# Latent attention: the scores of both heads in one group and the value products of both heads in one group, once per step

## The chip, the cores and the metric

The kernel runs on one core of one Trainium2 chip. Its time is the device time of that core in microseconds; the median of three runs of the kernel before is 2063.57 us (2062.77 to 2064.23). The engines are named as in the profile: PE is TensorE (PEld its weight loads), DVE is VectorE, ACT is ScalarE, POOL is GpSimd and SP is SyncE, which here only issues DMAs.

## The reference

A small Perceiver block in three parts, each added to `x` (16 batches, 64 tokens, 512 features): a cross attention over 1601 context tokens, a latent self attention with 128 heads, and a feed-forward with emulated fp8 rounding. The change touches the second part alone:

```python
c_q, c_kv = x @ Wq_down, x @ Wkv_down            # latent size 64
q_c = (c_q @ Wq_up).reshape(b, s, 128, 4)        # 128 heads of 4
q_r = (x @ Wq_rope).reshape(b, s, 128, 64)       # the large product
k_c = (c_kv @ Wk_up).reshape(b, s, 128, 4)
v_c = (c_kv @ Wv_up).reshape(b, s, 128, 4)
k_r = x @ Wk_rope                                # shared by all heads
scores = (einsum('bqhd,bkhd->bhqk', q_c, k_c) + einsum('bqhd,bkd->bhqk', q_r, k_r)) / scale
out = einsum('bhqk,bkhd->bqhd', softmax(scores), v_c)
```

## The kernel before

The program has four stages, one after the other, with a barrier between them: cross attention, projections of the latent attention, the latent attention itself (`phase_latent_attention`, from line 373), and the feed-forward with the output projection.

The latent attention takes the 128 heads in 64 pairs; `q` counts the pairs and one `step` is given to each. All of it is float32, and a float32 matmul shows as two loads and two matmul records (a transpose as one of each). For one pair PE does:

- `rope(q, s, half)`: the product of the pair's slice of `Wq_rope` with the 1024 tokens, in two halves of 512, each into its own PSUM tensor `rope_ps` (L479, 8 records of 512 columns, 128 x 128 weights). DVE and ACT each copy one head's 64 rows of it to `qb` and `qa` (L564, L634).
- `score(q, s, h)`: for head `h`, 16 small matmuls, one per batch, 64 columns of weights and 64 moving columns, which alternate between the two 64-column sides of the array (L494, 32 records). Head 0 uses 68 rows, head 1 uses 128.
- the softmax: `row_max` (DVE L569), `shift` (DVE L574), `exp` (ACT L639).
- `turn(q, h)`: 4 transposes of the probabilities (L502); ACT copies head 0's result (L648), DVE head 1's (L596).
- `values(q, s, h)`: 4 matmuls with 18 columns of weights each, at the four 32-column places of the array (L512, 8 records); ACT copies the result (`take`, L643).
- `back(q, h)`: one transpose of that result (L519), after which DVE inverts the sums (L580) and writes the normalised output (L590, two instructions).

The order on each engine is written out by hand in that engine's `step`. A step of PE runs through two similar halves, one per head: `rope` half, `values` of pair q-2, `score` of pair q-1, `back` of pair q-2, and a `turn`. So a pair's rope product, its scores and its values are made in three successive steps. The loop holds two steps (`s` is 0 and 1), with the first two and the last two written out. SP's `load` fetches the weights slice `wslot` (256 KB) and the content rows of `qa`, `qb`, `ka`, `kb`, and POOL's `fill` copies the values into `vpair` (called `vslot` in the code).

Of the kernel before, what the change touches and what calls it, by code (L numbers as in the profile page):

```python
# [13 lines left out]
BATCH, SEQ, DM = 16, 64, 512  # L14
# [3 lines left out]
PAIRS = BATCH // 2  # L18
# [39 lines left out]
def wait_count(eng, sem, value):  # L58

    if isinstance(value, int) and value <= 0:  # L60
        return
    eng.wait_ge(sem, value)
# [310 lines left out]
def phase_latent_attention(nc, a, ident, qc_d, kc_d, t, heads_out, wdeq, ahead):  # L373

    with ExitStack() as c:
# [6 lines left out]
        q_rows = (t["qa"], t["qb"])  # L382
        k_rows = (t["ka"], t["kb"])
# [86 lines left out]
        @block.tensor  # L470
        def _(pe):
            def rope(q, s, half):

                if half == 0:
                    pe.wait_ge(w_loaded[s], 8 * (q - s) + 16)
                wait_count(pe, rope_act[half], q)
                wait_count(pe, rope_dve[half], q)
                for ch in range(DC):
                    last = nc.tensor.matmul(rope_ps[half][:], wslot[s][:, ch, :],  # L479
                                            xT[:, ch, half * 512:(half + 1) * 512],  # L480
                                            start=(ch == 0), stop=(ch == DC - 1))
                last.then_inc(rope_ready[half], 1)

            def score(q, s, h):
                if h == 0:
                    pe.wait_ge(c_loaded[s], 32 * (q - s) + 64)
                ready = rope_act if h == 0 else rope_dve
                for half in range(2):
                    pe.wait_ge(ready[half], q + 1)
                wait_count(pe, shifted[h], q)  # L490
                for b in range(BATCH):
                    tok = slice(b * SEQ, (b + 1) * SEQ)
                    rows = slice((b % 2) * SEQ, (b % 2 + 1) * SEQ)
                    last = nc.tensor.matmul(score_ps[h][rows, b // 2, :], q_rows[h][s][:, tok], k_rows[h][s][:, tok],  # L494
                                            start=True, stop=True)
                last.then_inc(scored[h], 1)

            def turn(q, h):
                pe.wait_ge(exped[h], q + 1)
                wait_count(pe, pt_ready[h], q)  # L500
                for j in range(4):
                    last = nc.tensor.transpose(tr_ps[h][:, j, :],  # L502
                                               probs[h][:, 2 * j:2 * j + 2, :].rearrange("p a k -> p (a k)"), ident[:])
                last.then_inc(turned[h], 1)

            def values(q, s, h):

                pe.wait_ge(v_set, 4 * q + 4)
                wait_count(pe, o_done[h], 2 * q)
                pe.wait_ge(pt_ready[h], q + 1)  # L510
                for j in range(4):
                    last = nc.tensor.matmul(out_ps[h][32 * j:32 * j + 18, 0:P], vslot[s][:, h, j, :],  # L512
                                            probsT[h][:, j, :], start=True, stop=True)
                last.then_inc(pv_ready[h], 1)

            def back(q, h):

                pe.wait_ge(outT_ready[h], q + 1)
                nc.tensor.transpose(out_ps[h][:, P:2 * P], aoutT[h][:], ident[:]).then_inc(back_ready[h], 1)  # L519

            def step(q, s, first=False, second=False, new=True, old=True):

                if new:
                    rope(q, s, 0)
                if not (first or second):
                    values(q - 2, s, 0)
                if not first and old:
                    score(q - 1, 1 - s, 0)
                if not (first or second):
                    back(q - 2, 0)  # L530
                    turn(q - 2, 1)
                if new:
                    rope(q, s, 1)
                if not (first or second):
                    values(q - 2, s, 1)
                if not first and old:
                    score(q - 1, 1 - s, 1)
                if not (first or second):
                    back(q - 2, 1)
                if not first and old:  # L540
                    turn(q - 1, 0)

            pe.wait_ge(out_cleared, 1)
            step(0, 0, first=True)
            step(1, 1, second=True)
            with pe.Fori(2, NPAIR - 1, 2) as q:
                for s in range(2):
                    step(q + s, s)
            step(NPAIR, 0, new=False)
            step(NPAIR + 1, 1, new=False, old=False)  # L550

        @block.vector
        def _(dve):
# [13 lines left out]
            def row_max(q, h):  # L567
                dve.wait_ge(scored[h], q + 1)
                v.tensor_reduce(rmax[h][:], score_ps[h][:], AX_X, ALU.max).then_inc(max_ready[h], 1)  # L569
# [8 lines left out]
            def inverse(q, h):  # L578
                dve.wait_ge(back_ready[h], q + 1)
                v.reciprocal(rinv[h][:], out_ps[h][:, P:2 * P].rearrange("p (j n) -> p j n", n=32)[:, :, 16:18]  # L580
                             ).then_inc(inv_ready[h], 1)
# [14 lines left out]
                v.tensor_copy(probsT[h][:], tr_ps[h][:]).then_inc(pt_ready[h], 1)  # L596

            def step(q, s, first=False, second=False, new=True, old=True):
                mid = not (first or second)
                if new:  # L600
                    rope_copy(q, s, 0)
                if not first and old:
                    row_max(q - 1, 0)
                if mid:
                    inverse(q - 2, 0)
                    output(q - 2, 0)
                if not first and old:
                    shift(q - 1, 0)
                if mid:
                    turned_copy(q - 2, 1)  # L610
                if new:
                    rope_copy(q, s, 1)
                if not first and old:
                    row_max(q - 1, 1)
                if mid:
                    inverse(q - 2, 1)
                    output(q - 2, 1)
                if not first and old:
                    shift(q - 1, 1)

            step(0, 0, first=True)
            step(1, 1, second=True)
# [7 lines left out]
        def _(act):  # L630
# [17 lines left out]
                nc.scalar.copy(probsT[h][:], tr_ps[h][:]).then_inc(pt_ready[h], 1)  # L648

            def step(q, s, first=False, second=False, new=True, old=True):  # L650
                if new:
                    rope_copy(q, s, 0)
                if not (first or second):
                    take(q - 2, 0)
                if not first and old:
                    exp(q - 1, 0)
                if new:
                    rope_copy(q, s, 1)
                if not (first or second):
                    take(q - 2, 1)  # L660
                if not first and old:
                    exp(q - 1, 1)
                    turned_copy(q - 1, 0)

            step(0, 0, first=True)
            step(1, 1, second=True)
# [893 lines left out]
```

## Time and profile before

| | |
|---|---|
| median of the runs | 2063.57 us |
| the profiled execution | 2063.7 us, its span 2062.1 us |
| PE busy over the span | 1911.2 us, 93% |
| DVE, ACT, POOL busy | 1366.3, 835.6, 686.7 us |
| latent attention, first PE matmul to the end of the last output | 1056.18 to 1783.79 us |
| its steady part, us 1102 to 1766 | PE 662.56 busy of 664.00, DVE 343.45, ACT 190.87, clock 1.00 |

The time of the runs lies about 1.5 us over the span, which is what the profile shows from the first to the last instruction. "Clock" is the share of full TensorE speed that was granted, so 1.00 means 2.4 GHz. PE is called busy while any matmul is modelled as in flight, so at 99.8% busy the small pauses between groups of matmuls don't show as idle; they have to be read from the starts of the groups. In a timeline row the first number is the start of the group's first instruction and the second runs to the modelled end of its last one, and groups overlap for that reason.

### The profile page before, as it was taken

The numbers are of one execution on the slowest core, as the hardware profiler recorded it, in microseconds if no ns is written. First come the engines' busy times: TensorE is split into PE (matmuls) and PEld (weight loads), VectorE is DVE, ScalarE is ACT, GpSimd is POOL, SyncE is SP. The second block draws the span as 40 slices with busy tenths as digits, with TensorE's granted clock in tenths as the row PEclk, the third lists the DMA queues.
The fourth block names the chain that finished last, engine by engine and source line by source line (L and its number), as shares of the span: only waits on it lengthen the run. The fifth ranks groups of instructions, "written<-read, shape, count | busy, mean of one in ns | idle before, by whom it ended". The sixth has DMA issues, their size and how long they took to land. (4 is left out here: it accounts for less than half of the span.)

```text
span 2062.1 us, 46173 instructions
## 1 busy us (share of the span) xinstructions
PE 1911.2 (93%) x16192; PEld 1180.0 (57%) x16192; DVE 1366.3 (66%) x2123; ACT 835.6 (41%) x1888; POOL 686.7 (33%) x670
## 2 busy tenths in 40 slices
PE   3899999999999999999799999999999999899998
PEld 3566666666666666666445555555555555445444
DVE  7788888888888888855435555555555545359874
ACT  5455555555555555555432222222222222232111
POOL 3666666666666666764200000000000000000000
PEclk9999999999999999999899999999999999899999
DMA  4333444343334434332151010010110110020000
GB/s 139 104 107 94 124 120 123 116 125 114 104 100 122 122 115 125 118 104 71 30 209 30 28 32 27 31 32 26 31 32 25 32 32 25 2 72 5 11 11 15
DMA packets 119337, 148.75 MB, mean 72 GB/s; under 512 B 49088, under 2 KB 81472, under 8 KB 119296
## 3 DMA queue, kind: packets, MB, share of 16 engines
q1 hardware_dynamic: 113152, 115.45, 19.3%
q0 software_dynamic: 6144, 32.79, 4.7%
q8 instruction: 20, 0.33, 0.1%
q14 instruction: 21, 0.17, 0.0%
HBM read 106.50 MB, written 35.40 MB: 69 GB/s over the span
## 5 line engine op out<-in xcount | busy, mean ns | idle before, releaser
L1476 ACT ACTIVATE probsT<-tring 128x512 f32<-128x512 f32 (+1 forms) x896 | 452.5, 573 | 383.3 <-PE tring L1331 383.3
L1412 DVE CUSTOM_DVE_ANT_0 shift<-scores,maskrow 128x1601 f32<-128x1601 f32 x256 | 466.7, 1823 | 190.3 <-PE scores L1318 190.3
L1217 POOL TENSOR_SCALAR shift<-shift,negmax 128x1601 f32<-128x1601 f32 x256 | 428.0, 1673 | 331.0 <-DVE negmax L1412 329.3
L479 PE MATMUL rope_ps<-xT,wslot 128*128 128x512 f32 x1024 | 462.8, 595 | 4.1 <-DMA wslot<-in_wq_rope 4.1
L1331 PE MATMUL tring<-ident,shift 128*128 128x128 f32 x3072 | 390.5, 277 | 0.0
L1331 PEld LDWEIGHTS tring<-ident,shift 128*128 128x128 f32 x3072 | 332.9, 141 | 69.9 <-issue 54.4
L479 PEld LDWEIGHTS rope_ps<-xT,wslot 128*128 128x128 f32 x1024 | 185.6, 191 | 191.0 <-issue 190.9
L1318 PE MATMUL scores<-kslot,qslot 96*128 96x512 bf16 (+1 forms) x1024 | 218.7, 336 | 75.3 <-DVE negmax L1412 69.0
L460 POOL COPY vpair<-vnat 64x32 f32 (+1 forms) x256 | 52.9, 207 | 699.8 <-PE out_ps L512 646.6
L1354 PE MATMUL opsum<-probsT,vslot 128*17 128x256 f32 (+1 forms) x3328 | 243.3, 381 | 4.4 <-ACT outslot L1488 1.6
L564 DVE COPY qb<-rope_ps 64x512 f32<-64x512 f32 x128 | 88.9, 695 | 235.3 <-PE rope_ps L479 235.3
L639 ACT ACTIVATE aprobs<-aprobs 128x512 f32<-128x512 f32 x128 | 80.6, 629 | 356.6 <-DVE aprobs L574 356.6
L1318 PEld LDWEIGHTS scores<-kslot,qslot 96*128 96x128 bf16 x1024 | 89.9, 98 | 151.6 <-DVE negmax L1412 78.9
L1354 PEld LDWEIGHTS opsum<-probsT,vslot 128*17 128x17 f32 (+1 forms) x3328 | 104.4, 97 | 114.5 <-issue 38.4
L569 DVE TENSOR_REDUCE rmax<-score_ps 128x8 f32<-128x512 f32 x128 | 88.5, 691 | 96.5 <-PE score_ps L494 96.5
L634 ACT COPY qa<-rope_ps 64x512 f32<-64x512 f32 x128 | 74.0, 578 | 161.4 <-PE rope_ps L479 161.4
L881 PE MATMUL up_ps<-w0T,rowT 128*128 128x512 f32 (+1 forms) x256 | 101.3, 542 | 2.7 <-ACT rowT L821 2.7
L891 PE MATMUL down_ps<-w1T,hT 128*128 128x512 f32 x224 | 99.3, 601 | 1.1 <-ACT hT L823 1.1
L574 DVE TENSOR_TENSOR aprobs<-score_ps,rmax 128x512 f32<-128x512 f32 x128 | 88.6, 692 | 4.0
L502 PE MATMUL tr_ps<-ident,aprobs 128*128 128x128 f32 x512 | 78.2, 276 | 0.0
L512 PEld LDWEIGHTS out_ps<-aprobsT,vpair 128*18 128x18 f32 x1024 | 17.4, 96 | 102.5 <-issue 79.7
L494 PE MATMUL score_ps<-ka,qa 68*64 68x64 f32 x2048 | 74.6, 226 | 0.0
(150 smaller groups left out, 2078.3 us busy)
## 6 DMA issues: line engine op xcount, KB each, us to landing
kparts_scratch<-kpart POOLq DMA_DIRECT2D x48, 400.2 KB, 4.4
kslot<-kparts_scratch SPq DMA_DIRECT2D x128, 150.1 KB
wslot<-in_wq_rope SPq DMA_DIRECT2D x64, 256.0 KB, 2.6
vslot<-in_ctx_v SPq DMA_DIRECT2D x128, 110.5 KB, 5.3
kfull<-in_ctx_kT POOLq DMA_DIRECT2D x16, 800.5 KB, 9.0
kslot<-kparts_scratch SPq DMA_DIRECT2D x128, 100.1 KB
wdeq_scratch<-wdone SPq DMA_DIRECT2D x28, 256.0 KB, 6.6
wslots<-wdeq_scratch SPq DMA_DIRECT2D x28, 256.0 KB, 5.6
```

Of the source, the lines that this page charges most:

```text
L479: last = nc.tensor.matmul(rope_ps[half][:], wslot[s][:, ch, :], xT[:, ch, half * 512:(half + 1) * 512], start=(ch == 0), stop=(ch == DC - 1))
L564: v.tensor_copy(q_rows[1][s][ROPE:, half * 512:(half + 1) * 512], rope_ps[half][ROPE:, :]).then_inc(rope_dve[half], 1)
L569: v.tensor_reduce(rmax[h][:], score_ps[h][:], AX_X, ALU.max).then_inc(max_ready[h], 1)
L574: v.tensor_tensor(probs[h][:], score_ps[h][:], rmax[h][:].rearrange("p (a o) -> p a o", o=1).to_broadcast([P, PAIRS, SEQ]), ALU.subtract). ...
L881: last = nc.tensor.matmul(up_ps[g][:, 0:hi - lo], rowT[:, i % 2, ch, :], w0T[:, ch, lo:hi], start=(ch == 0), stop=(ch == DC - 1))
L891: last = nc.tensor.matmul(down_ps[i % 2][:], hT[:, ch, :], w1T[:, ch, :], start=(ch == 0), stop=(ch == FC - 1))
L1217: g.tensor_scalar(shift[j][:, 0:CTX_LEN], shift[j][:, 0:CTX_LEN], -1.0, negmax[:, j:j + 1], ALU.mult, ALU.add).then_inc(moved, 1)
L1318: last = nc.tensor.matmul(sc_flat[:, lo:hi], qslot[s][:, h, :], kslot[s][:, lo:hi], start=True, stop=True)
L1331: last = nc.tensor.transpose(tring[:, ring_at(k + 1, chunk), q * P:(q + 1) * P], shift[j][:, at:at + P], ident[:])
L1354: last = nc.tensor.matmul(opsum[at:at + HD + 1, 0:2 * P], vslot[s][0:rows, tile, :], probsT[s][0:rows, tile, :], start=(tile < COL_TILES), ...
L1412: v.tensor_tensor_reduce(out=shift[j][:, 0:CTX_LEN], in0=sc_flat[:, 0:CTX_LEN], in1=maskrow[:], scale=-1.0, scalar=3.0e38, op0=ALU.add, op ...
L1476: a.activation(dst, src, ACT.Exp).then_inc(exped, 1)
```

## The change

`score` no longer takes one head. It runs first over batches 0 to 7 for head 0 and then head 1, then over batches 8 to 15 for both, and it waits for the rope copies of the second half only ahead of the second part. It is called for the pair of the same step, right after that pair's rope product, and the two `values` follow it, for the pair before. `turn` of head 1 moves from one step later to the same step as that of head 0. The orders of DVE and ACT follow.

```diff
-            def score(q, s, h):
-                if h == 0:
-                    pe.wait_ge(c_loaded[s], 32 * (q - s) + 64)
-                ready = rope_act if h == 0 else rope_dve
+            def score(q, s):
+
+                pe.wait_ge(c_loaded[s], 32 * (q - s) + 64)
                 for half in range(2):
-                    pe.wait_ge(ready[half], q + 1)
-                wait_count(pe, shifted[h], q)
-                for b in range(BATCH):
...
+                    pe.wait_ge(rope_act[half], q + 1)
+                    pe.wait_ge(rope_dve[half], q + 1)
+                    for h in range(2):
+                        if half == 0:
+                            wait_count(pe, shifted[h], q)
+                        for b in range(half * PAIRS, (half + 1) * PAIRS):
...
+                        if half == 1:
+                            last.then_inc(scored[h], 1)
@@ PE step
                 if new:
                     rope(q, s, 0)
                 if not (first or second):
-                    values(q - 2, s, 0)
-                if not first and old:
-                    score(q - 1, 1 - s, 0)
-                if not (first or second):
                     back(q - 2, 0)
-                    turn(q - 2, 1)
-                if new:
-                    rope(q, s, 1)
-                if not (first or second):
-                    values(q - 2, s, 1)
-                if not first and old:
-                    score(q - 1, 1 - s, 1)
-                if not (first or second):
                     back(q - 2, 1)
                 if not first and old:
                     turn(q - 1, 0)
+                if new:
+                    rope(q, s, 1)
+                if not first and old:
+                    turn(q - 1, 1)
+                if new:
+                    score(q, s)
+                if not first and old:
+                    values(q - 1, 1 - s, 0)
+                    values(q - 1, 1 - s, 1)
@@ DVE step
+                if not first and old:
+                    for h in range(2):
+                        row_max(q - 1, h)
+                        shift(q - 1, h)
                 if new:
                     rope_copy(q, s, 0)
...
+                if not (first or second):
+                    for h in range(2):
+                        inverse(q - 2, h)
+                        output(q - 2, h)
                 if new:
                     rope_copy(q, s, 1)
                 if not first and old:
-                    row_max(q - 1, 1)
...
+                    turned_copy(q - 1, 1)
@@ ACT step: the order is now
                     exp(q - 1, 0)
                     take(q - 2, 0)
                     take(q - 2, 1)
                     exp(q - 1, 1)
                     rope_copy(q, s, 0)
                     turned_copy(q - 1, 0)
                     rope_copy(q, s, 1)
```

On PE, the second half of the second step of the loop, before: the names are the tensors written and read, and the brackets name the semaphores waited for.

```order
L502 MATMUL tr_ps<-ident,aprobs 128x128 [waits apt_ready1,exped1]
L502 MATMUL tr_ps<-ident,aprobs 128x128 x3
L479 MATMUL rope_ps<-xT,wslot 128x512 [waits rope_dve1,rope_act1]
L479 MATMUL rope_ps<-xT,wslot 128x512 x3
L512 MATMUL out_ps<-aprobsT,vpair 18x128 [waits apt_ready1,ao_done1,v_set]
L512 MATMUL out_ps<-aprobsT,vpair 18x128 x3
L494 MATMUL score_ps<-kb,qb 64x64 [waits shifted1,rope_dve1,rope_dve0]
L494 MATMUL score_ps<-kb,qb 64x64 x15
L519 MATMUL out_ps<-ident,aoutT 128x128 [waits aoutT_ready1]
L502 MATMUL tr_ps<-ident,aprobs 128x128 [waits apt_ready0,exped0]
L502 MATMUL tr_ps<-ident,aprobs 128x128 x3
L546 REGISTER_ALU
```

The same place now, on PE, from the second head's first scores of a step to the rope product of the next step (L496 is the scores, L515 the values).

```order
L496 MATMUL score_ps<-kb,qb 64x64 [waits shifted1]
L496 MATMUL score_ps<-kb,qb 64x64 x7
L496 MATMUL score_ps<-ka,qa 64x64 [waits rope_dve1,rope_act1]
L496 MATMUL score_ps<-ka,qa 64x64 x7
L496 MATMUL score_ps<-kb,qb 64x64 x8
L511 ISA
L62 REGISTER_ALU [waits v_set]
L515 MATMUL out_ps<-aprobsT,vpair 18x128 [waits apt_ready0,ao_done0]
L515 MATMUL out_ps<-aprobsT,vpair 18x128 x3
L515 MATMUL out_ps<-aprobsT,vpair 18x128 [waits apt_ready1,ao_done1,v_set]
L515 MATMUL out_ps<-aprobsT,vpair 18x128 x3
L479 MATMUL rope_ps<-xT,wslot 128x512 [waits rope_dve0,rope_act0,w_loaded1]
```

The narrow products (64 and 18 columns of weights) stood in two places of a step, each between products with 128 columns; they now stand in one place. Inside the scores PE has a new wait, for the copies of the rope half made just before.

On DVE, in the loop before, from one head's shift to the next one's:

```order
L574 TENSOR_TENSOR aprobs<-score_ps,rmax 128x512 [waits turned0,amax_ready0]
L596 COPY aprobsT<-tr_ps 128x512 [waits apv_ready1,turned1]
L564 COPY qb<-rope_ps 64x512 [waits scored1,rope_ready1]
L569 TENSOR_REDUCE rmax<-score_ps 128x8 [waits scored1]
L580 RECIPROCAL arinv<-out_ps 128x8 [waits aback_ready1]
L590 ISA [waits inv_ready1]
L590 TENSOR_TENSOR heads_out<-out_ps,arinv 64x8x4
L590 ISA
L590 TENSOR_TENSOR heads_out<-out_ps,arinv 64x8x4
L574 TENSOR_TENSOR aprobs<-score_ps,rmax 128x512 [waits turned1,amax_ready1]
```

The same engine now, from the second head's output to the shifts of both heads in the next step:

```order
L580 RECIPROCAL arinv<-out_ps 128x8 [waits aback_ready1]
L590 ISA [waits inv_ready1]
L590 TENSOR_TENSOR heads_out<-out_ps,arinv 64x8x4
L590 ISA
L590 TENSOR_TENSOR heads_out<-out_ps,arinv 64x8x4
L564 COPY qb<-rope_ps 64x512 [waits scored1,rope_ready1]
L596 COPY aprobsT<-tr_ps 128x512 [waits apv_ready1,turned1]
L569 TENSOR_REDUCE rmax<-score_ps 128x8 [waits scored0]
L574 TENSOR_TENSOR aprobs<-score_ps,rmax 128x512 [waits turned0,amax_ready0]
L569 TENSOR_REDUCE rmax<-score_ps 128x8 [waits scored1]
L574 TENSOR_TENSOR aprobs<-score_ps,rmax 128x512 [waits turned1,amax_ready1]
```

The rope copy of the second half stands behind both heads' outputs, and the copy of the turned probabilities behind it; the maxima and shifts of both heads now come together.

## Rows read from the trace of the kernel before

**Rows 1.** The page: the span, and PE's busy time and instructions.
```profile
span 2062.1 us, 46173 instructions
...
PE 1911.2 (93%) x16192; PEld 1180.0 (57%) x16192; DVE 1366.3 (66%) x2123; ACT 835.6 (41%) x1888; POOL 686.7 (33%) x670
```

**Rows 2.** Windows: stretch, length, busy (count) by engine, clock, DMA share, GB/s.
```profile
1102.00:1766.00 664.00, 662.56 (x6330) 368.26 (x6326) 343.45 (x779) 190.87 (x416) 49.58 (x240) 1.00 0.10 29
1766.00:1790.00 24.00, 16.55 (x128) 10.77 (x129) 6.20 (x18) 5.07 (x11) 0.00 (x0) 0.57 0.00 1
```

**Rows 3.** Timeline of PE, one step: start us, length us, line, names, count.
```profile
1397.60 3.60 PE L479 MATMUL rope_ps<-xT,wslot 128*128 128x512 f32 x8
...
1408.71 3.60 PE L479 MATMUL rope_ps<-xT,wslot 128*128 128x512 f32 x8
1412.24 0.41 PE L512 MATMUL out_ps<-aprobsT,vpair 128*18 128x128 f32 x8
1412.59 1.15 PE L494 MATMUL score_ps<-ka,qa 68*64 68x64 f32 x32
1413.67 0.33 PE L519 MATMUL out_ps<-ident,aoutT 128*128 128x128 f32 x1
1413.84 0.60 PE L502 MATMUL tr_ps<-ident,aprobs 128*128 128x128 f32 x4
1414.27 3.60 PE L479 MATMUL rope_ps<-xT,wslot 128*128 128x512 f32 x8
```

**Rows 4.** Timeline of PE's weight loads: inside the scores, inside a rope product.
```profile
1407.61 0.44 PEld L494 LDWEIGHTS score_ps<-kb,qb 128*64 128x64 f32 x12
...
1409.15 0.19 PEld L479 LDWEIGHTS rope_ps<-xT,wslot 128*128 128x128 f32 x1 [0.24 <-issue]
...
1411.29 0.19 PEld L479 LDWEIGHTS rope_ps<-xT,wslot 128*128 128x128 f32 x1 [0.24 <-issue]
```

**Rows 5.** Timeline of PE at the stage's start: scores and rope products side by side.
```profile
1068.91 1.15 PE L494 MATMUL score_ps<-ka,qa 68*64 68x64 f32 x32
1069.99 3.70 PE L479 MATMUL rope_ps<-xT,wslot 128*128 128x512 f32 x8
1073.62 1.15 PE L494 MATMUL score_ps<-kb,qb 128*64 128x64 f32 x32
```

**Rows 6.** Timeline of PE in the cross attention: 26 narrow matmuls, then transposes.
```profile
505.15 1.90 PE L1354 MATMUL opsum<-probsT,vslot 128*17 128x256 f32 x26
506.98 1.20 PE L1331 MATMUL tring<-ident,shift 128*128 128x128 f32 x9
```

**Rows 7.** Timeline of DVE in one half of a step.
```profile
1401.24 0.69 DVE L564 COPY qb<-rope_ps 64x512 f32<-64x512 f32 x1 [2.04 <-PE rope_ps L479]
1402.67 0.69 DVE L569 TENSOR_REDUCE rmax<-score_ps 128x8 f32<-128x512 f32 x1 [0.74 <-PE score_ps L494]
1403.28 0.20 DVE L580 RECIPROCAL arinv<-out_ps 128x8 f32<-128x8 f32 x1
...
1404.06 0.69 DVE L574 TENSOR_TENSOR aprobs<-score_ps,rmax 128x512 f32<-128x512 f32 x1
1404.67 0.68 DVE L596 COPY aprobsT<-tr_ps 128x512 f32<-128x512 f32 x1
```

**Rows 8.** PE's sequencer by line: the loop's end at L546, a turn's wait.
```profile
L546 PEldq ALU_OP  x1: 36/36/36, 1407.7 to 1407.7; - x1
...
L546 PEldq FUSED_REGOPS  x1: 50/50/50, 1408.1 to 1408.1; - x1
...
L62 PEldq EVENT_SEMAPHORE  x1: 51/51/51, 1402.0 to 1402.0; - x1
```

**Rows 9.** Timeline of the end of the stage: PE, then DVE's last output.
```profile
1762.37 0.41 PE L512 MATMUL out_ps<-aprobsT,vpair 128*18 128x128 f32 x8
...
1767.27 0.63 PE L512 MATMUL out_ps<-aprobsT,vpair 128*18 128x128 f32 x8 [2.71 <-ACT aprobsT L648]
...
1783.38 0.41 DVE L590 TENSOR_TENSOR heads_out<-out_ps,arinv 64x32 f32<-64x32 f32 x2
```

More of the change, by code:

```diff
@@ L482, in rope @@
                 last.then_inc(rope_ready[half], 1)
-            def score(q, s, h):
-                if h == 0:
-                    pe.wait_ge(c_loaded[s], 32 * (q - s) + 64)
-                ready = rope_act if h == 0 else rope_dve
+            def score(q, s):
+                pe.wait_ge(c_loaded[s], 32 * (q - s) + 64)
                 for half in range(2):
-                    pe.wait_ge(ready[half], q + 1)
-                wait_count(pe, shifted[h], q)
-                for b in range(BATCH):
[L492 to L496, printed above, removed]
+                    pe.wait_ge(rope_act[half], q + 1)
[4 more added lines that the diff above has]
+                        for b in range(half * PAIRS, (half + 1) * PAIRS):
+                            tok = slice(b * SEQ, (b + 1) * SEQ)
+                            rows = slice((b % 2) * SEQ, (b % 2 + 1) * SEQ)
+                            last = nc.tensor.matmul(score_ps[h][rows, b // 2, :], q_rows[h][s][:, tok],
+                                                    k_rows[h][s][:, tok], start=True, stop=True)
+                        if half == 1:
+                            last.then_inc(scored[h], 1)
             def turn(q, h):
@@ L598, in step @@
             def step(q, s, first=False, second=False, new=True, old=True):
-                mid = not (first or second)
+                if not first and old:
+                    for h in range(2):
+                        row_max(q - 1, h)
+                        shift(q - 1, h)
                 if new:
                     rope_copy(q, s, 0)
[L602 to L610, printed above, removed]
+                if not (first or second):
+                    for h in range(2):
+                        inverse(q - 2, h)
+                        output(q - 2, h)
                 if new:
@@ L613, in step @@
                 if not first and old:
-                    row_max(q - 1, 1)
[L615 to L619, printed above, removed]
+                    turned_copy(q - 1, 1)
             step(0, 0, first=True)
@@ L650, in step @@
             def step(q, s, first=False, second=False, new=True, old=True):
-                if new:
-                    rope_copy(q, s, 0)
+                if not first and old:
+                    exp(q - 1, 0)
                 if not (first or second):
                     take(q - 2, 0)
[L655 to L659, printed above, removed]
                     take(q - 2, 1)
@@ L662, in step @@
                     exp(q - 1, 1)
+                if new:
+                    rope_copy(q, s, 0)
+                if not first and old:
                     turned_copy(q - 1, 0)
+                if new:
+                    rope_copy(q, s, 1)
             step(0, 0, first=True)
```

## The prediction

> **What bounds the kernel now.** I read the page first, then the windows of the stage that the change touches, then PE's timeline inside it. PE is busy for 93% of the span [rows 1], and in the steady part of the latent attention for 662.56 of 664.00 us at full clock, with DVE at 343 us [rows 2]. So nobody keeps PE waiting there, and a change of order can gain only what PE itself loses between its groups of matmuls, besides what is lost at the two ends of the stage. The reader is to see in the timeline that one step takes 1408.71 - 1397.60 = 11.11 us, and that its half splits by starts into rope 3.53, values 0.35, scores 1.08, back 0.17 and turn 0.43 us [rows 3].
>
> Which part of this is streaming? Inside a rope product a new load starts every (1411.29 - 1409.15) / 5 = 0.428 us, so eight records stream for 3.43 us [rows 4]; the rope takes 3.53 until the values begin, 0.10 more. Four transposes take 0.43, 0.11 each, but the single transpose of back, which comes right after the scores, takes 0.17, 0.06 more [rows 3]. Twelve loads of the scores are six pairs, one on each side of the array; the last starts 0.44 - 0.14 = 0.30 after the first, which is 0.0585 a pair [rows 4]. Sixteen pairs are 0.94, against 1.08 measured, 0.14 more [rows 3]. The values run four records at a time, two waves of 0.11 or 0.22 against 0.35, 0.13 more [rows 3]. So each of the three changes of width in a half (128 to 18, 18 to 64, 64 to 128 columns of weights) costs about 0.14: some 0.095 before the next group starts and 0.05 in its first records. From transposes to rope there is nothing, though PE has waits to pass there too: 0.43 for four [rows 3]. The start of the stage shows it a second way: a rope product that lies between two scores takes 1073.62 - 1069.99 = 3.63, that is 0.20 over its streaming, 0.10 at each side [rows 5]. That is six changes in a step, some 0.8 of its 11.11 us.
>
> Between these figures stands a rule of the Trainium skill (TensorEngine Tiling, Key Properties): changing the tiling mode drains the engine, while going from tile to tile doesn't. What the trace shows is a cost at each change of width and none between groups of the same width. By the rule the order of heads inside one group is free, although head 0 has 68 rows and head 1 has 128.
>
> **The change part by part, steady state.** The step has the same matmuls, the same copies and DMAs. PE's new sequence is rope 0, back, back, turn 0, rope 1, turn 1, scores, values, values: three changes of width instead of six. Its length from the rows:
> - rope 0 after the values: 3.43 + 0.10 = 3.53 (the price of entry as in rows 5);
> - two backs at 0.11 = 0.22, turn 0 0.44, rope 1 3.43;
> - turn 1 with the exit to 64 columns: 0.44 + 0.095 = 0.53;
> - scores: one group of 1.08 and sixteen more pairs at 0.0585 = 0.94, together 2.02;
> - values: 0.345 and two more waves at 0.109 = 0.56.
> The sum is 10.73, or 0.38 less than 11.11. The alternation of 68 and 128 rows inside the scores has no row of its own. The nearest is the cross attention's group of 26 narrow matmuls, the last two of which have 65 rows after 24 with 128 (the last context tile): 6 + 2 waves of 0.213 (256 columns, two passes of 128 columns being 0.107) are 1.71, and the group takes 506.98 - 505.15 = 1.83 to the next one [rows 6], so 0.12 are left, one exit and no more. I take zero for it; the upper bound is 0.14 for each of three changes in a step.
>
> What is newly on a path: (a) The second part of the scores waits for the copies of rope 1 of the same step. Call E the end of rope 1's streaming. The copy starts at E + 0.20 (a rope record is modelled as 0.59 long against 0.43 of streaming, and the copy began 0.11 after the values did, which began 0.10 after the end [rows 3, 7]) and takes 0.69 [rows 7]: E + 0.9, some E + 1.1 past PE's two waits. PE wants it after turn 1 and sixteen pairs: 0.53 + 0.05 + 0.94 = E + 1.52. Spare: 0.4 us. Behind that wait stand the rest of the scores, the values and the next rope. (b) DVE must be free at E + 0.20. Its work after the previous scores is max, shift, max, shift (0.73 from max to shift, 0.61 from one to the next [rows 7]), the copy of rope 0 at about the end of that product, and two times 0.78 for inverse and output (1404.06 - 1403.28 [rows 7]). With the step's start at zero the copy begins near 3.6 and the outputs end near 5.8; the copy of rope 1 is due at 7.8. Spare: 2 us. (c) The turned copy of head 1 starts at E + 0.8, after the rope copy, and ends at E + 1.5; the values begin at E + 2.55. Spare: 0.9. (d) Each exp has 2 us and more before its turn. (e) SP's waits: `scored` comes in the pair's own step, and the content rows have over a step to land; the weights are issued sooner than before. POOL has two steps for its four copies. All of these I cost at nothing, hidden by two rope products of 3.43.
>
> (f) The loop's end. PE's sequencer runs ahead of the array, and it passed the wait of a turn at 1402.0 [rows 8], 0.55 after the scores at 1401.47 began, when 15 of 32 score records were left with their loads, and the back: it is some 32 instructions ahead. At the loop's end it dispatches nothing for some 0.5 us (1407.7 to 1408.1 [rows 8], and register work and a wait). Before, turn and back, and half of the scores, lay queued under it. Now only the last score pairs and the sixteen instruction pairs of the values do. By my count values 1 is dispatched near the end of the scores, and the next rope about 0.6 to 0.7 later, against 0.65 when the array wants it. Bounds: 0 to 0.5 for each of 31 rounds, 0 to 16 us; I take 0.06, 2 us, since the count comes out level. The Trainium skill (TensorE: Matmul & The Clock Gate, the table of specs) gives TensorE's queue a depth of 64. The trace here looks like half of that. With 64 the branch would be hidden wholly, and the sum below would be 2 us lower.
>
> **The ends of the stage.** Start: rope 0 and 1 of pair 0 end at 1068.91 - 3.53 = 1065.38 [rows 5]. Then, with the terms above, scores 0.10 + 2.02, rope 3.53, turn 0.44, rope 3.43, turn 0.53, scores 2.02, values 0.56: step 2 begins at 1078.0. Now 61 steps of 10.73 and 3.53 + 0.22 + 0.44 + 3.43 put the end of the last rope at 1740.4 us. Before it is 1762.37 - 0.10 = 1762.27, and the stage ended at 1783.38 + 0.41 = 1783.79, 21.5 later, through four half steps that each wait for the softmax of the other, at a clock of 0.57 [rows 2, 9]. Now the last scores come in the same step as the last rope, and one chain is left after them, from E: scores 2.5, shift of head 1 done 5.0 (two max and shift pairs on DVE), exp 5.6, turn at half clock 7.0, copy 7.7, values, take, back 9.3, two outputs 10.0. End of stage: 1750.4, so 33.4 us earlier. Of this 61 x 0.38 = 23 is the steady part, and 10 the ends. The feed-forward starts cold as before and I leave it as it is.
>
> **Sum.** 33.4 less 2 for the loop's end is 31.4. Against the profiled execution (2062.1 span, 2063.7 with what lies around it; the median of the runs is 0.1 lower): 2063.6 - 31.4 = 2032.2.
>
> **The rivals.**
> 1. PE's sequencer runs dry. The queue of small matmuls is short in time: 32 instructions of scores are 0.47 us, and each wait takes about 0.12. If every loop end costs 0.5 and the waits inside the group 0.1 a step, 31 x 0.5 + 62 x 0.1 = 22 us of the gain go: 2052. For it: the count of (f) is level. Against: before the values too, waits came in such stretches without a loss.
> 2. The pauses belong to each group that waits, not to the width. Then the steady part gains nothing and only the ends do: 2063.6 - 10 = 2054. Against: transposes to rope, waits and no pause.
> 3. The change of rows inside the scores costs 0.14 three times a step: 61 x 0.42 = 26 back, 2058.
> 4. Slower: the wait for the copies of the same step. If the copy came so late that PE waits more than 31.4 / 62 = 0.5 a step, that is 0.9 later than in (a), the kernel is slower. One mechanism would do it: DVE still in the outputs of both heads (2 x 0.78) when rope 1 ends, and the copy behind them, 1.56 - 0.4 = 1.16 a step, 62 x 1.16 = 72 in all, of which the gain takes 31: 2104. Against: 2 us spare in (b).
>
> **How the numbers follow.** Forecast 74% (2029 to 2041 with half-sized losses at the loop's end), rival 1 in full 8%, rival 2 5%, rival 3 6%, rival 4 and kin 4%, the rest 3% for no change by a mixture. The time is 2032.2. The range is 2027 to 2045: the lower end is no loss at the loop's end and 3 us for roundings of 0.05 a step, the upper one takes in a third to half of rivals 1 and 3. A difference of 0.2%, 4 us, is about what can be told from no change. Rivals 1 to 3 are all faster by that, so faster 93%, same 3%, slower 4%.
>
> **What would show it.** In the changed profile a step should take 10.7 to 10.8 us from rope to rope; the scores start 0.53 after turn 1 and take 2.02 for 64 records without a pause after the 32nd (a pause there is rival 4, pauses after 16 and 48 as well are rival 3); values of 0.56 and then rope at once; every second one later by some 0.1 to 0.5 would be rival 1. The copies of rope 1 should end while the first part of the scores runs. From the end of the last rope to that of the last output 10 us. If the step is still at 11.1 with this order, my reading of the pauses is wrong; if it is longer, look at the wait inside the scores.

## The result and the profile after

The changed kernel takes 2030.28 us (2029.27 to 2031.32), beside 2063.17 for the kernel before in the same session: a ratio of 0.984, interval 0.9823 to 0.9857, or 32.9 us less. The forecast was 2032.2.

The page of the kernel after: its span, PE's busy time, and PE's clock in 40 slices.

```profile
span 2029.4 us, 46233 instructions
...
PE 1883.0 (93%) x16192; PEld 1189.0 (59%) x16192; DVE 1378.8 (68%) x2123; ACT 841.8 (41%) x1888; POOL 687.1 (34%) x670
...
PEclk9899999999999999999989999999999999999999
```

PE's instructions are the same in number as in [rows 1], and its share is still 93%: the page alone doesn't show where 33 us went. The windows of the stage, with columns as in [rows 2], don't either:

```profile
1102.00:1735.00 633.00, 633.00 (x6254) 375.18 (x6253) 348.82 (x767) 195.41 (x411) 48.60 (x235) 1.00 0.10 30
1735.00:1760.00 25.00, 21.56 (x155) 12.31 (x154) 10.74 (x30) 7.22 (x17) 0.25 (x2) 0.86 0.00 1
```

PE is as full as before; it does the same work in less time. The timeline of PE answers to [rows 3]. L496 is the scores (four groups of 16 records, head 0 and head 1 of each part), L515 the values, L522 the back, L505 the turns.

```profile
1401.00 3.67 PE L479 MATMUL rope_ps<-xT,wslot 128*128 128x512 f32 x8
1404.51 0.38 PE L522 MATMUL out_ps<-ident,aoutT 128*128 128x128 f32 x2
1404.73 0.60 PE L505 MATMUL tr_ps<-ident,aprobs 128*128 128x128 f32 x4
1405.16 3.60 PE L479 MATMUL rope_ps<-xT,wslot 128*128 128x512 f32 x8
1408.60 0.60 PE L505 MATMUL tr_ps<-ident,aprobs 128*128 128x128 f32 x4
1409.13 0.69 PE L496 MATMUL score_ps<-ka,qa 68*64 68x64 f32 x16
1409.64 0.64 PE L496 MATMUL score_ps<-kb,qb 128*64 128x64 f32 x16
1410.11 0.64 PE L496 MATMUL score_ps<-ka,qa 68*64 68x64 f32 x16
1410.58 0.64 PE L496 MATMUL score_ps<-kb,qb 128*64 128x64 f32 x16
1411.14 0.63 PE L515 MATMUL out_ps<-aprobsT,vpair 128*18 128x128 f32 x16
1411.71 3.70 PE L479 MATMUL rope_ps<-xT,wslot 128*128 128x512 f32 x8
1415.24 0.38 PE L522 MATMUL out_ps<-ident,aoutT 128*128 128x128 f32 x2
```

By starts: rope 3.51 behind the loop's branch and 3.53 otherwise, both backs 0.22, turn 0.43, rope 3.44, turn with its exit 0.53, scores 2.01, values 0.57. There is no pause between the four parts of the scores (0.51 with the entry, then 0.47, 0.47, and 0.56 with the exit), though PE passes a wait at the second and at the third. To get the mean step over the loop, take the start of the first rope product of step 2, where the loop begins, and of step 63, the last one:

```profile
1078.65 3.70 PE L479 MATMUL rope_ps<-xT,wslot 128*128 128x512 f32 x8
...
1734.02 3.70 PE L479 MATMUL rope_ps<-xT,wslot 128*128 128x512 f32 x8
```

(1734.02 - 1078.65) / 61 = 10.744 us a step, against 11.115 before (half of 22.23 for two): 0.371 less, 22.6 us over the 61 steps. The wait of the scores is covered, as DVE's timeline shows:

```profile
1408.80 0.70 DVE L564 COPY qb<-rope_ps 64x512 f32<-64x512 f32 x1 [1.80 <-PE rope_ps L479]
1409.53 0.69 DVE L596 COPY aprobsT<-tr_ps 128x512 f32<-128x512 f32 x1
1410.80 0.69 DVE L569 TENSOR_REDUCE rmax<-score_ps 128x8 f32<-128x512 f32 x1 [0.57 <-PE score_ps L496]
```

The copy of the second half ends at 1409.50, and PE begins the part that needs it at 1410.11. DVE had been idle for 1.80 us ahead of the copy. Last, the end of the stage, to be held against [rows 9]:

```profile
1741.65 0.60 PE L505 MATMUL tr_ps<-ident,aprobs 128*128 128x128 f32 x4
...
1744.19 0.63 PE L515 MATMUL out_ps<-aprobsT,vpair 128*18 128x128 f32 x16
1746.13 0.50 PE L522 MATMUL out_ps<-ident,aoutT 128*128 128x128 f32 x2 [1.31 <-ACT aoutT L636]
...
1748.84 0.41 PE L515 MATMUL out_ps<-aprobsT,vpair 128*18 128x128 f32 x8 [0.53 <-DVE aprobsT L596]
```

and DVE's timeline, its last two instructions of the stage:

```profile
1750.47 0.41 DVE L590 TENSOR_TENSOR heads_out<-out_ps,arinv 64x32 f32<-64x32 f32 x2
```

From the end of the last rope product (1741.65) to that of the last output (1750.88) it is 9.2 us, against 21.5 before. The whole stage, from 1057.06 to 1750.88, takes 693.8 instead of 727.6: 33.8 less, of which 22.6 are the steps and 11.2 the ends. The stage began 0.9 us later in this execution, before anything that was changed, and the feed-forward takes 278.5 instead of 278.3 (2029.4 - 1750.88). 33.8 - 0.9 - 0.2 is the 32.7 between the spans.

### The profile page after: what moved, and what is told of

The parts are those of the page before. It is cut to its first block and busy times, and to the rows that moved or that the text cites. A ratio compares the mean times of both kernels' runs of the same rounds, so it can differ in the third digit from the quotient of the medians.

```text
span 2029.4 us, 46233 instructions
## 1 busy us (share of the span) xinstructions
PE 1883.0 (93%) x16192; PEld 1189.0 (59%) x16192; DVE 1378.8 (68%) x2123; ACT 841.8 (41%) x1888; POOL 687.1 (34%) x670
## 5 line engine op out<-in xcount | busy, mean ns | idle before, releaser
L479 PE MATMUL rope_ps<-xT,wslot 128*128 128x512 f32 x1024 | 468.1, 600 | 3.7 <-DMA wslot<-in_wq_rope 3.7
L496 PE MATMUL score_ps<-ka,qa 68*64 68x64 f32 x2048 | 84.6, 225 | 0.0
L505 PEld LDWEIGHTS tr_ps<-ident,aprobs 128*128 128x128 f32 x512 | 61.9, 141 | 34.2 <-issue 33.7
L496 PE MATMUL score_ps<-kb,qb 128*64 128x64 f32 x2048 | 81.5, 222 | 0.0
```

## The experiments

Theory: between groups of matmuls whose weights differ in width (128, 64 or 18 columns), PE loses about 0.14 us; the change halves these places, and its shorter chain of stages drains faster. The rivals were that the pauses belong to waits, to the change of rows, to the scores or the values alone, or that the ends gave the gain. Each experiment was timed beside the kernel before. In the table are the median, the mean length of two steps in the trace (from rope to rope, the loop's end in it), and the drain, from the end of the last rope product to the end of the last output.

| kernel | changes of width a step | median us | two steps us | drain us |
|---|---|---|---|---|
| before | 6 | 2063.2 to 2064.6 | 22.230 | 21.5 |
| changed | 3 | 2030.3 | 21.487 | 9.2 |
| e7, changed again | 3 | 2030.2 | 21.487 | 9.2 |
| e1, values apart | 5 | 2047.2 | 22.027 | 10.6 |
| e2, scores apart | 5 | 2049.6 | 22.104 | 9.5 |
| e9, both apart | 7 | 2071.4 | 22.775 | 12.0 |
| e3, heads alternate | 3 | 2032.0 | 21.501 | 10.4 |
| e4, four waits | 3 | 2038.6 | 21.772 | 9.2 |
| e5, scores a step later | 3 | 2032.7 | 21.480 | 14.9 |
| e6, two pairs together | 1.5 | 2021.1 | 21.002 | 20.5 |
| e8, e6 with a short drain | 1.5 | 2019.7 | 21.0 | 16.3 |

**e1: the values of the two heads apart.**

```diff
...
                     rope(q, s, 1)
                 if not first and old:
+                    values(q - 1, 1 - s, 0)
                     turn(q - 1, 1)
                 if new:
                     score(q, s)
                 if not first and old:
-                    values(q - 1, 1 - s, 0)
                     values(q - 1, 1 - s, 1)
```

> The changed kernel, with the values of head 0 moved to between the rope product of the second half and the turn of head 1; the values of head 1 stay behind the scores. The same matmuls, but five changes of width in a step instead of three. Theory (a change of the weights' width costs PE about 0.14 us): two more changes, 2 x 0.14 = 0.28 us a step, over 62 steps 17 to 18 us, so a step of 11.03 and a time of about 2048 us. Rival (the pauses belong to groups that wait for semaphores, whose number is the same): no change, 2030. Rival (the gain of the steady part came from the values being together, the scores' place is indifferent): the whole 0.38 a step is lost, 2053.

Measured: 2047.2 us, ratio to before 0.9918 (0.9901 to 0.9935). Two steps take 0.540 more than in the changed kernel, that is 0.135 for each of the four changes added in them. PE's timeline of this kernel, from a rope product to the scores:

```profile
1412.69 3.60 PE L479 MATMUL rope_ps<-xT,wslot 128*128 128x512 f32 x8
1416.21 0.41 PE L515 MATMUL out_ps<-aprobsT,vpair 128*18 128x128 f32 x8
1416.56 0.66 PE L505 MATMUL tr_ps<-ident,aprobs 128*128 128x128 f32 x4
1417.15 0.69 PE L496 MATMUL score_ps<-ka,qa 68*64 68x64 f32 x16
```

The rope is 3.52 to the values instead of 3.44 to a turn, and the four transposes take 0.59 instead of 0.53: that is the exit ahead of the values and the slower first record behind them, at a new place. The same PE work and the same waits cost more by where they stand. So the pauses don't belong to waiting groups (2030), nor to the place of the values alone (2053). The price is a little higher than 0.135, as this kernel pays nothing at the loop's end:

```profile
1408.15 0.41 PE L515 MATMUL out_ps<-aprobsT,vpair 128*18 128x128 f32 x8
1408.49 3.70 PE L479 MATMUL rope_ps<-xT,wslot 128*128 128x512 f32 x8
...
1419.16 0.41 PE L515 MATMUL out_ps<-aprobsT,vpair 128*18 128x128 f32 x8
1419.51 3.70 PE L479 MATMUL rope_ps<-xT,wslot 128*128 128x512 f32 x8
```

From the values to the rope it is 0.34 with the loop's branch between them and 0.35 without, while the changed kernel loses some 0.02 a round there (below). With that put right, a change costs 0.14 in e1.

**e2: the scores apart.** The turn of head 1 stands between the two parts of the scores.

```diff
...
                     rope(q, s, 1)
+                if new:
+                    score(q, s, (0,))
                 if not first and old:
                     turn(q - 1, 1)
                 if new:
-                    score(q, s)
+                    score(q, s, (1,))
...
```

> The changed kernel, with the turn of head 1 moved to between the two parts of the scores (batches 0 to 7, then 8 to 15). The values stay together. Again five changes of width instead of three, made of other products. Theory (price per change, whatever the products): the same as for the values apart, about 0.28 us a step, 2048 us, if the copy of the turned probabilities of head 1, which now starts about 1.2 us later, is still done before its values (estimate: 0.2 us to spare). Rival (what pairs with the values costs, the scores nothing): 2030. If the copy is late, PE stands before the second values in the trace, and the time is above 2048 by that.

Measured: 2049.6 us (0.9925, 0.9909 to 0.9942). Two steps are 0.617 longer, 0.154 a change, with quite other products than in e1. The excess of 0.02 over e1's price is not at the changes but at the loop's end:

```profile
1409.43 0.63 PE L516 MATMUL out_ps<-aprobsT,vpair 128*18 128x128 f32 x16
1410.08 3.67 PE L479 MATMUL rope_ps<-xT,wslot 128*128 128x512 f32 x8
...
1420.52 0.63 PE L516 MATMUL out_ps<-aprobsT,vpair 128*18 128x128 f32 x16
1421.09 2.41 PE L479 MATMUL rope_ps<-xT,wslot 128*128 128x512 f32 x5
```

From the values to the rope it is 0.65 where the loop branches (0.60 in about half of the rounds) and 0.57 where it doesn't. The turned copy ends later here (DVE's copy ran from 1408.46 to 1409.15), so PE's sequencer passes its wait for it later and reaches the branch later. The rival by which the scores' place costs nothing (2030) falls.

**e3: the heads alternate inside the scores.**

```diff
...
-                    for h in range(2):
...
-                        for b in range(half * PAIRS, (half + 1) * PAIRS):
...
+                    for pair in range(half * PAIRS // 2, (half + 1) * PAIRS // 2):
+                        for h in range(2):
+                            for b in (2 * pair, 2 * pair + 1):
...
```

> The changed kernel, with the order inside the scores changed: heads alternate with every two batches, so the weights go from 68 rows to 128 rows or back 15 times in a step instead of 3. Theory (a change of rows costs nothing, only the width does): the scores still take 2.02 us, the time is 2030, at most 1 us more, since head 0's scores are complete 0.4 us later in the last step. Rival (a change of rows costs as much as one of width, 0.14): 12 more in a step, 1.7 us, over 100 us more, 2135. A tenth of that, 0.01 us a change, would show as 8 us.

Measured: 2032.0 us, ratio 0.984 (0.9823 to 0.9856), the same as the changed kernel. Two steps take 21.501 against 21.487, for 24 more alternations of 68 and 128 rows: 0.6 ns each at most. The order of heads inside one group is free. The drain is 1.2 us longer, which is more than the 0.4 by which head 0's scores are complete later. The rest is the clock: in e3's drain PE was idle for 1.66 us ahead of the backs, and the two turns behind them took 1.88 (1747.96 to 1749.84), at a granted clock of 0.67 over 1746 to 1752. In the changed kernel it was idle for 1.31, the clock stayed at 1.00 over 1744.5 to 1750.5, and the two turns took 1.43 (1746.46 to 1747.89), 0.24 of them idle.

**e4: four more waits ahead of the rope product.**

```diff
                 if half == 0:
+                    if not isinstance(q, int):
+                        pe.wait_ge(c_loaded[0], 16)
+                        pe.wait_ge(c_loaded[1], 16)
+                        pe.wait_ge(v_set, 4)
+                        pe.wait_ge(w_loaded[1 - s], 16)
                     pe.wait_ge(w_loaded[s], 8 * (q - s) + 16)
```

> The changed kernel with four more waits ahead of the rope product of the first half in the 62 steps of the loop, on semaphores that have long been reached. This asks how far PE's sequencer is ahead of the array where the values end. Each wait takes it about 0.125 us, 0.5 together. Theory (it is some 32 instructions ahead; at the loop's end nothing is left to spare, in the other steps some 0.4 us): 0.4 to 0.5 us more in the steps behind the branch, 0.1 in the others, 31 x 0.55 = 17 us, 2047. Rival (the queue is 64 deep, so the scores cover all of it): no change, 2030. Rival (each wait costs the array its 0.125): 62 x 0.5 = 31 us, 2061.

Measured: 2038.6 us (0.9877, 0.986 to 0.9893), 8 more than the changed kernel, half of what the theory said, and 9 from the one rival and 22 from the other. PE's timeline has it all in every second step:

```profile
1404.29 0.63 PE L520 MATMUL out_ps<-aprobsT,vpair 128*18 128x128 f32 x16
1405.19 3.67 PE L484 MATMUL rope_ps<-xT,wslot 128*128 128x512 f32 x8 [0.26 <-DMA ka<-kc_scratch]
...
1415.33 0.63 PE L520 MATMUL out_ps<-aprobsT,vpair 128*18 128x128 f32 x16
1415.89 3.70 PE L484 MATMUL rope_ps<-xT,wslot 128*128 128x512 f32 x8
```

0.90 behind the branch and 0.56 otherwise, against 0.61 (1400.39 to 1401.00) and 0.57 in the changed kernel. The DMA named as the releaser had landed long before; it is the last of several semaphores. So behind the branch the added 0.29 comes through whole: the changed kernel has nothing to spare there. In the other steps the waits cost nothing, so at least as much is spare. That it was 0.29 and not 0.5 is a matter of count: two waits and one register operation were added to PE's sequencer ahead of the rope, at about 0.1 each, since several waits ride on one instruction.

**e5: the scores one step later.**

```diff
...
-                if new:
-                    score(q, s)
-                if not first and old:
-                    values(q - 1, 1 - s, 0)
-                    values(q - 1, 1 - s, 1)
...
+                if on(q - 1):
+                    score(q - 1, 1 - s)
+                if on(q - 2):
+                    values(q - 2, s, 0)
+                    values(q - 2, s, 1)
```

The turns, the backs and the orders of DVE and ACT are shifted by one pair in the same way, and one step is added at the end.

> The changed kernel with the scores of a pair made one step later (pair q-1 in step q), and everything behind them one step later too. The same groups and three changes of width in a step, but no wait for copies of the same step, and one more step to fill and to drain. It separates the steady part from the ends. Theory (steady part by changes of width alone, the rest of the gain by a shorter drain): a step of 10.74 as in the changed kernel; the last rope product ends some 3.7 us earlier since less lies before it, the drain behind it grows from 9.2 to about 15 us; together 2 us more, 2032. Rival (the wait inside the scores costs something in each step): the step gets shorter than 10.73, by 0.05 that is 3 us less, 2029. Rival (the ends gave most of the gain by having less lag): 2040.

Measured: 2032.7 us (0.9851, 0.9835 to 0.9867). Two steps take 21.480 against 21.487, so the wait for the copies of the same step costs the changed kernel at most 0.004 us a step. The drain is 14.9 instead of 9.2, as expected; the last rope product ends 2.6 us earlier within the stage, where 3.7 were expected (why is left open). The steps keep their whole gain while the ends lose 3 us of theirs: the two gains are separate, and the rival that gives the ends the larger part falls.

**e6: two pairs in one group.** The loop holds the same two steps, as rope, turn, rope, turn, rope, turn, rope, turn, then the scores of both pairs and the values of two earlier pairs.

```diff
+                if new:
+                    rope(q, 0, 0)
+                if backs:
+                    for s in range(2):
+                        for h in range(2):
+                            back(q - 4 + s, s, h)
+                if turns:
+                    turn(q - 2, 0, 0)
...
+                if new:
+                    score(q, 0)
+                    score(q + 1, 1)
+                if turns:
+                    for s in range(2):
+                        for h in range(2):
+                            values(q - 2 + s, s, h)
```

> The theory carried further: two pairs of heads share one group of scores and one group of values, so there are three changes of width in two steps instead of six. It needs four PSUM banks for the scores; the turned probabilities and the outputs have one bank each, so their copies and transposes wait for each other. Theory: 3 x 0.14 = 0.43 us less in two steps, 30 rounds, 13 us; the fill and the drain get longer, by my estimate 3 to 4 us net; together 2020 to 2022 us. Rival (the shared banks make PE wait, for the turned copy before each turn or the outputs before the values): more than 2030. Rival (no more to be had from grouping): 2034.

Measured: 2021.1 us, ratio to before 0.9794 (0.9778 to 0.9811). That is 9.1 below the changed kernel run beside it, e7, and the intervals don't meet. PE's timeline of one group:

```profile
1409.38 0.64 PE L497 MATMUL score_ps<-kb,qb 128*64 128x64 f32 x16
1409.95 1.07 PE L517 MATMUL out_ps<-aprobsT,vpair 128*18 128x128 f32 x32
1410.95 3.70 PE L480 MATMUL rope_ps<-xT,wslot 128*128 128x512 f32 x8
```

Two steps take 0.485 less than in the changed kernel, for three changes less: 0.16 each, 14.5 us over 30 rounds. The loop's end costs nothing here: from the 32 records of the values to the rope it is 1.00, where 0.57 and four more waves at 0.109 make 1.01. The stage as a whole takes 685.2 against 693.8, 8.6 less, so 5.9 went to the longer ends. Both were reckoned smaller, 13 and 3 to 4, and the sum came out as expected (2020 to 2022).

**e7: the changed kernel again.**

> The changed kernel as it is, beside the two above on the same chip, so that they can be compared with it directly. Both theories: 2030.

Measured: 2030.2 us, ratio 0.984 (0.9823 to 0.9856), and two steps of 21.487 us as in the first trace of it.

**e8: e6 with a shorter drain.** The last two pairs are written out:

```diff
+            turn(q - 2, 0, 1)
+            score(q, 0)
+            rope(q + 1, 1, 0)
...
+            score(q + 1, 1)
+            for s in range(2):
+                for h in range(2):
+                    values(q - 2 + s, s, h)
+            turn(q, 0, 0)
...
+            turn(q, 0, 1)
```

> The kernel with two pairs in one group, with its last two pairs written out: the scores of pair 62 come right after its rope product instead of 7 us later, and its turns follow the last group of values. The loop is the same, one round less. In the kernel it starts from, the drain from the last rope product to the last output takes 20.5 us. Theory: two changes of width more, 0.3, and a drain of about 15, since pair 62's softmax is done by then and the four turns no longer stand behind it: 5 us less, 2016 us. Rival (the shared banks for the turned probabilities and the outputs set the drain, not the softmax): 19 to 20 us of drain, 2020.

Measured: 2019.7 us (0.9789, 0.9772 to 0.9805), the fastest, though its interval overlaps e6's. It missed the 2016. The drain did fall by 4.2 to 16.3, but 2.5 came in ahead of it: I had counted the two changes of width that move there and forgot that the scores of pair 62 themselves, 1.9 us, move ahead of the last rope product too (0.3 and 1.9 of the 2.5). The shared banks count as well: in the drain PE waits 0.87 and 0.77 us for a turned copy ahead of the last two turns, and 0.88 for the outputs' copies.

```profile
1730.53 0.63 PE L506 MATMUL tr_ps<-ident,aprobs 128*128 128x128 f32 x4 [0.87 <-DVE aprobsT L634]
1731.92 0.63 PE L506 MATMUL tr_ps<-ident,aprobs 128*128 128x128 f32 x4 [0.77 <-ACT aprobsT L712]
...
1735.89 1.11 PE L524 MATMUL out_ps<-ident,aoutT 128*128 128x128 f32 x4 [0.88 <-ACT aoutT L707]
```

**e9: seven changes of width.** Both splits, with the turn of head 1 cut in two:

```diff
...
-                    turn(q - 1, 1)
+                    values(q - 1, 1 - s, 0)
+                    turn(q - 1, 1, (0, 1))
                 if new:
-                    score(q, s)
+                    score(q, s, (0,))
                 if not first and old:
-                    values(q - 1, 1 - s, 0)
+                    turn(q - 1, 1, (2, 3))
+                if new:
+                    score(q, s, (1,))
+                if not first and old:
                     values(q - 1, 1 - s, 1)
```

> The changed kernel with both splits at once: the values of head 0 ahead of the turn of head 1, two of the turn's transposes ahead of the first part of the scores and two between the parts. Seven changes of width in a step instead of three, one more than in the kernel before, and the short drain of the changed kernel. Theory (the price adds up, 0.1375 a change): 4 x 0.1375 = 0.55 us a step, 11.3 in all, 62 x 0.55 = 34 us more, 2064, the same as the kernel before, although its ends are 10 us shorter. Rival (the price is paid for the first change and less for the next): well under that, 2050.

Measured: 2071.4 us, slower than before (1.0042, 1.0028 to 1.0056), and 7 over the theory. Two steps take 1.288 more than in the changed kernel, of which eight changes at 0.135 explain 1.08. Most of the rest is again the loop's end, and the drain, which the theory took as unchanged, is 2.8 longer:

```profile
1408.18 0.41 PE L518 MATMUL out_ps<-aprobsT,vpair 128*18 128x128 f32 x8
1408.53 3.70 PE L479 MATMUL rope_ps<-xT,wslot 128*128 128x512 f32 x8
...
1419.49 0.41 PE L518 MATMUL out_ps<-aprobsT,vpair 128*18 128x128 f32 x8
1420.02 3.67 PE L479 MATMUL rope_ps<-xT,wslot 128*128 128x512 f32 x8
```

0.53 with the branch and 0.35 without. In that kernel only one head's values lie queued ahead of the branch, and the sequencer gets to them late: the turned copy ended at 1419.21, and its wait is passed at 1419.24, 0.25 ahead of the values. In e1 the same eight records lie ahead of the branch, but the copy had ended by 1406.93, the wait is passed at 1407.49, 0.66 ahead of the values, and the branch costs nothing. So it is the time of that wait that counts, and not the number of records behind it. What was 0.04 in the changed kernel and 0.04 to 0.08 in e2 is 0.18 here, some 5.6 us over 31 rounds.

## Why the prediction was right

By its own steps:

- **PE bounds the steady part, and its loss is at the changes of width.** Right. The price of 0.14, read from differences of starts in [rows 3 to 5], was 0.135 in e1 and up to 0.16 in e6; the three changes that the change itself took away gave 0.371 a step, 0.12 each. The step came to 10.744 where 10.73 was worked out. Each term held within 0.02: rope 3.53, turn with exit 0.53, scores 2.01 for 2.02, values 0.57 for 0.56. The 0.0585 for a pair of scores does not follow from [rows 4] as it is written there (0.30 over five pairs is 0.06), but it is what the changed kernel shows: sixteen records, eight pairs, in 0.47.
- **The change from 68 to 128 rows is free.** Right, on the thin ground of [rows 6]; e3 shows it directly, and rival 3 falls. By the Trainium skill (TensorEngine Tiling, Key Properties) a change of the tiling mode drains the engine and a change of tile doesn't; e3 agrees.
- **The pauses don't belong to waits (rival 2).** Right: e1 has the same waits and 0.27 a step more, and e4 four more and nothing where there is cover.
- **The wait inside the scores (rival 4).** It was given 0.4 us to spare behind PE's two waits, or 0.6 from the end of the copy, and the copy ended 0.61 ahead of the part that needs it; e5 takes the wait away and gains 0.004 a step. DVE was expected 2 us free ahead of it, and sat idle for 1.8.
- **The loop's end (rival 1).** The count was "level", and it was: e4 shows that nothing is left to spare behind the branch. The term of the sum was mis-sized, 2 us taken and about 0.6 measured: the rope comes 0.04 later (0.61 against 0.57) and 0.02 is got back in the rope product itself (3.51 against 3.53), so 0.02 a round is lost. Its bound of 0.5 a round was not idle, as e9 shows with 0.18.
- **The depth of PE's run-ahead.** The estimate of 32 instructions from one row against the 64 of the Trainium skill (TensorE: Matmul & The Clock Gate, the table of specs). By the 64 the branch would have been covered, so that the time (not the sum of the gain, as it is written there) would be 2 us lower, and something left for e4's waits; they came through whole, so the measurement speaks for the shorter lead. A second reading gives about the same number: in the changed kernel the sequencer reached the first wait of the values at 1399.83, as the fourth group of scores began, so some 15 score records and their loads were left, about 30 instructions.
- **The ends.** 10.2 us were forecast and 11.2 measured. The drain was worked out as 10.0 and took 9.2, and step 2 began 0.2 earlier within the stage than reckoned. The main step that was off in the drain is the clock: the turn behind the last scores was reckoned at half clock, as in [rows 9], but its transposes ran at full speed (0.60 for four at 1746.46), with 1.00 granted over 1744.5 to 1750.5 (0.86 over 1735 to 1760, against 0.57 in [rows 2]). PE had been idle for 1.3 us at most ahead of it, not 2.7. Two smaller errors nearly cancel: from the end of the copy to that of the back it took 0.9 instead of 1.6, and the two outputs took 1.3 instead of 0.7. The working also has a slip: 1078.0 + 61 x 10.73 + 7.62 is 1740.15, and not 1740.4.

The sum was 31.4, made of 23.2 for the steps, less 2 for the loop's end, and 10.2 for the ends. Measured were 22.6 with the loop's end in it, and 11.2: 33.8 for the stage, 2.4 more than forecast, of which 1.1 are not in the spans, as the stage began later and the last part was 0.2 longer. The medians moved by 32.9.

## What to carry to other kernels

Where PE is full and yet only "busy", take the starts of its groups from the timeline, subtract streaming (the records times their spacing inside a long group, here 0.428 us for 512 float32 columns), and see which neighbours leave a remainder. Groups of narrow matmuls (18 or 64 columns of weights) are worth collecting, since each change of width costs about the same whatever products stand beside it; here three of them less in each of 61 steps were 1.1% of the kernel, and taking two pairs together gave another 0.4%. After that, look at what the sequencer must do between the last short matmuls and the next long one: a loop's branch there has little cover, or none.

## What the runs showed of the hardware

A change of the weights' width between 128, 64 and 18 columns cost 0.12 to 0.16 us at full clock, in two parts: about 0.09 before the next group's first record, and 0.04 to 0.1 in its first records. Where the cost arises is shown; why the array pauses there is not. PE's sequencer took about 0.5 us for the loop's end, and in a stretch of small matmuls between nothing (e1, e6) and 0.18 us of it (e9) reached the array, with 0.04 in the changed kernel. I had not expected that the price of the branch would depend on DVE's copy: what matters is when the last wait ahead of the branch is passed, not whether the array itself ever waits.
